# Reciprocal roots of the layer norms on GpSimd as powers of -1/2, and a shared last normalisation

**Profile.** One profiled execution on the slowest core, in us unless ns is written; L12 is line 12 of the kernel. 1 busy time (PEld: TensorE's weight loads), 2 busy tenths in 40 slices (PEclk: granted clock), 3 DMA queues, 4 the chain that ended last, 5 costly groups with the idle time before them and its releaser, 6 DMA issues. The chain is left out here.

```text
span 568.3 us, 12429 instructions; the slowest of 8 cores (562.9 to 568.3 us)
## 1 busy us (share of the span) xinstructions
PE 537.6 (95%) x4648; PEld 219.5 (39%) x4648; DVE 463.1 (81%) x766; ACT 390.7 (69%) x773; POOL 205.8 (36%) x338
## 2 busy tenths in 40 slices
PE   4999879999999999999999999999979899999994
PEld 2647622123232323232323232323235566565662
DVE  2677869899999999999999999992357876796565
ACT  1476500599999999999999999998754564252322
POOL 9343610022354245524642354324402233223330
PEclk9897965599999999999999999999999999999999
DMA  8532940548765875587658755841010000001001
GB/s 220 155 112 91 130 88 2 90 83 119 100 104 100 118 95 108 96 125 101 113 106 130 99 110 114 119 88 47 2 48 2 1 0 2 2 1 37 1 2 37
DMA packets 36530, 44.05 MB, mean 78 GB/s; under 512 B 8467, under 2 KB 27061, under 8 KB 36470
## 3 DMA queue, kind: packets, MB, share of 16 engines
q1 hardware_dynamic: 35830, 42.62, 42.3%
q10 hardware_dynamic: 640, 0.64, 0.5%
HBM read 34.14 MB, written 6.59 MB: 72 GB/s over the span
## 5 line engine op out<-in xcount | busy, mean ns | idle before, releaser
L1087 DVE TENSOR_REDUCE mx<-s 128x1 f32<-128x1024 f32 x256 | 296.1, 1216 | 9.5 <-PE s L1236 7.8
L1066 ACT ACTIVATE pt<-s 128x512 f32<-128x512 f32 x512 | 273.4, 599 | 17.3 <-PE s L1252 14.1
L1236 PE MATMUL s<-ka,qa 64*128 64x512 f16 x512 | 167.7, 407 | 5.3 <-DMA qa<-em 4.0
L1278 PE MATMUL acc<-pt,v 128*32 128x256 f32 x2048 | 164.5, 393 | 0.7
L1252 PE MATMUL s<-qa,ka 64*128 64x512 f16 x512 | 158.7, 386 | 0.1
L1278 PEld LDWEIGHTS acc<-pt,v 128*32 128x32 f32 x2048 | 40.9, 108 | 98.2 <-ACT pt L1066 70.7
L1252 PEld LDWEIGHTS s<-qa,ka 64*128 64x128 f16 x512 | 35.5, 93 | 103.8 <-ACT pt L1066 71.1
L1933 PE MATMUL gu<-x_hi,gu_w 128*128 128x512 f16 x232 | 73.6, 378 | 0.0
L1505 POOL TENSOR_TENSOR h_lo<-hh,h_hi 128x512 f16<-128x512 f32 x31 | 35.9, 1160 | 97.0 <-ACT h_hi L1557 97.0
L1596 ACT ACTIVATE sg<-gu 128x512 f32<-128x512 f32 x31 | 18.5, 596 | 71.3 <-PE gu L1933 68.7
L928 POOL TENSOR_TENSOR mb<-mfull,down 128x8 f16<-128x8 f32 x16 | 3.5, 222 | 135.3 <-DVE mfull L1091 135.3
(11 more groups left out here) (298 smaller groups left out, 610.3 us busy)
## 6 DMA issues: line engine op xcount, KB each, us to landing
qa<-s_q SPq DMA_DIRECT2D x96, 128.0 KB, 4.4
ka<-s_k SPq DMA_DIRECT2D x96, 64.0 KB, 4.8
qa<-em SPq DMA_DIRECT2D x134, 16.0 KB, 1.8
s_k<-parts SPq DMA_DIRECT2D x8, 256.0 KB, 2.2
s_wide<-em SPq DMA_DIRECT2D x15, 128.0 KB, 6.1
qa<-s_wide SPq DMA_DIRECT2D x30, 64.0 KB, 4.6
gu_w<-in_gate SPq DMA_DIRECT2D x15, 128.0 KB, 5.1
gu_w<-in_up SPq DMA_DIRECT2D x15, 128.0 KB, 4.9
```

The costliest lines, as they stand in the source:

```text
L1066: nc.scalar.activation(pt[:, tile % PTS], s2[:, entry % RINGS], ACT.Exp, scale=1.0 / SCORE_UNIT).then_inc(s2_free, 1)
L1087: nc.vector.reduce_max(mx[:, h % TINY, tq, half:half + 1], s1[:, entry % 2].rearrange("p a k -> p (a k)"), AX_X).then_inc(s1_free, 1)
L1236: mm = nc.tensor.matmul(s1[:, entry % 2, w % 2], qa[0:ROWS, h % 2, kc, tq * P:(tq + 1) * P], ka[0:ROWS, h % 2, kc * CHUNK:(kc + 1) * CHUNK ...
L1278: last = nc.tensor.matmul(acc[i * VW:(i + 1) * VW, h % 2], v[:, h, k], probs, start=(k == 0), stop=(k == KT - 1))
```

**Starting point.**

- median of 3 runs: 569.27 us (569.2 to 578.26)
- profiled execution: 570.11 us; span of its slowest core 568.3 us
- spans of the eight cores: 562.9 to 568.3 us
- busy over the span: PE, DVE, ACT, POOL: 95%, 81%, 69%, 36%
- 448 to 471 us: PE, DVE, ACT, POOL busy: 23.00, 18.02, 13.89, 8.43 us
- 503 to 512 us: PE, DVE, ACT, POOL busy: 9.00, 7.73, 6.16, 2.55 us
- 559 to 568 us: PE, DVE, ACT, POOL busy: 1.47, 6.17, 2.23, 1.22 us
- ScalarE's table loads in the experts' stage: 10, of 1283 ns each
- GpSimd's wait for ScalarE's high halves (`h_hi`): 97.0 us over 30 waits

**Reference program.**

```python
def _layernorm(x, axis=-1, eps=1e-05):
    m = jnp.mean(x, axis=axis, keepdims=True)
    v = jnp.var(x, axis=axis, keepdims=True)
    return (x - m) / jnp.sqrt(v + eps)

# X is 4 x 2048 x 256; attention over selected 32 x 32 blocks, 16 heads
x = _layernorm(x + attention(x))
# routed experts (top 2 of 16, 15 with weights, the 16th passes x on) and a shared expert
for e in range(15):
    y = silu(flat @ gate[e]) * (flat @ up[e]) @ down[e]
    routed = routed + combine[:, e:e + 1] * y
shared = silu(causal_conv3(h)) * (h @ shared_up) @ shared_down
x = _layernorm(x + shared + routed)
```

**Modification.** The square root on ScalarE and the reciprocal on VectorE are replaced by two instructions of GpSimd: epsilon is added to the variance, and the sum is raised to the power -0.5 against a tile of constants. ScalarE loses its loads of the square root's table and the way back to silu's. For the last chunk's back norm, VectorE makes -mean x root of the first 256 tokens in one small instruction (`shifted`), ScalarE normalises those tokens as root x ysum + shifted, and VectorE normalises the other 256 as before. Each half has its own semaphore for its store. At the end of the attention ScalarE loads silu's table instead of the square root's.

```diff
-                nc.scalar.activation(neg[:], identity[:, 0:1], ACT.Sqrt)
+                nc.scalar.activation(neg[:], identity[:, 0:1], ACT.Silu)
...
-                    sp.wait_ge(end_y, i + 1)
+                    sp.wait_ge((end_y, end_y2)[i], 1)
...
             # GpSimd
+                def root(dst, var):
+
+                    roots[0] += 1
+                    rows, count = dst.shape
+                    nc.gpsimd.tensor_scalar(veps[0:rows, roots[0] - 1, 0:count], var, EPS_LN, None, ALU.add).then_inc(added, 1)
+                    pool.wait_ge(added, roots[0])
+                    nc.gpsimd.tensor_tensor(dst, veps[0:rows, roots[0] - 1, 0:count], minus_half[0:rows, 0:count], ALU.pow).then_inc(rooted, 1)
+
+                roots = [0]
+                nc.gpsimd.memset(minus_half[:], -0.5).then_inc(consts, 1)
+                pool.wait_ge(consts, 2)
+
+                pool.wait_ge(var1, 1)
+                root(rstd[:, 0], mv[:, 0, :, 1])
+                root(hstd[:, 1:2], hmv[:, 1:2])
                 for n in range(LAST):
...
+                    if n == NORMALISE_AT - 1:
+                        pool.wait_ge(var1, 2)
+                        root(rstd[:, 0], mv[:, 0, :, 1])
+                    if n == ITEMS + FINISH - 1:
+                        pool.wait_ge(var2, 1)
+                        root(rstd[:, 1], mv[:, 1, :, 1])
                     pool.wait_ge(h_hi_ready, n + 1)
...
+                for i in range(2):
+                    js = slice(i * HALF_J, (i + 1) * HALF_J)
+                    pool.wait_ge(end_var, i + 1)
+                    root(rstd[:, 1, js], mv[:, 1, js, 1])
...
             # ScalarE
-                def root(var, ready, done, count, s):
-                    preload(ACT.Sqrt)
-                    act.wait_ge(ready, count)
-                    nc.scalar.activation(std[:, s], var, ACT.Sqrt, bias=eps[:, 0:1]).then_inc(done, 1)
-                    if count > 1 or s:
-                        preload(ACT.Silu)
...
-                end_roots()
+                for j in range(HALF_J):
+                    act.wait_ge(end_shift, 1)
+                    scaled = nc.scalar.activation(y[:, (QCH - 1) % 2, j], ysum[:, (QCH - 1) % 2, j], ACT.Identity,
+                                                  bias=shifted[:, j:j + 1], scale=rstd[:, 1, j:j + 1])
+                scaled.then_inc(end_y, 1)
...
             # VectorE, normalise and end_normalise
-                    nc.vector.reciprocal(rstd[:, which], std[:, which]).then_inc(seq, 1)
+                    dve.sem_inc(seq, 1)
...
-                        dve.wait_ge(end_std, i + 1)
-                        nc.vector.reciprocal(rstd[:, 1, js], std[:, 1, js]).then_inc(end_steps, 1)
-                        dve.wait_ge(end_steps, 4 + i + 1)
+                        dve.wait_ge(rooted, 2 * QCH + i + 1)
+                        if i == 0:
+
+                            nc.vector.scalar_tensor_tensor(shifted[:], mv[:, 1, js, 0], -1.0, rstd[:, 1, js], ALU.mult, ALU.mult).then_inc(end_shift, 1)
+                            continue
                         for j in range(i * HALF_J, (i + 1) * HALF_J):
                             last = nc.vector.tensor_scalar(y[:, s, j], ysum[:, s, j], mv[:, 1, j, 0:1], rstd[:, 1, j:j + 1],
                                                            ALU.subtract, ALU.mult)
-                        last.then_inc(end_y, 1)
+                        last.then_inc(end_y2, 1)
```

More of the change, by code:

```diff
@@ L1399, in ffn @@
         SHARED_AT = (5, 7, 9, 11, 13)
-        TAKE_AT, VARIANCE_ROOT_AT, NORMALISE_AT = 5, 6, 7
+        TAKE_AT, NORMALISE_AT = 5, 7
         sh_w = sb("sh_w", [P, TAPS + 2, D])
@@ L1415, in ffn @@
         mv = sb("mv", [P, 2, TJ, 2])
-        std = sb("std", [P, 2, TJ])
+        shifted = sb("shifted", [P, TJ // 2])
         rstd = sb("rstd", [P, 2, TJ])
@@ L1437, in ffn @@
         turned, hi_half, xt_half, route_ready = (sem(n) for n in ("turned", "hi_half", "xt_half", "route_ready"))
-        halo_std, halo_seq, halo_norm, halo_turned, halo_x_ready = (
-            sem(n) for n in ("halo_std", "halo_seq", "halo_norm", "halo_turned", "halo_x_ready"))
+        halo_seq, halo_norm, halo_turned, halo_x_ready = (sem(n) for n in ("halo_seq", "halo_norm", "halo_turned", "halo_x_ready"))
         silu_done, h_ready, yd_ready, yd_free = (sem(n) for n in ("silu_done", "h_ready", "yd_ready", "yd_free"))
-        var1, std1, var2, std2 = (sem(n) for n in ("var1", "std1", "var2", "std2"))
+        var1, var2, rooted = (sem(n) for n in ("var1", "var2", "rooted"))
+        added = sem("added")
+        veps, minus_half = sb("veps", [P, 6, TJ]), sb("minus_half", [P, TJ])
         x1_ready, xt_ready, logit_ready, exp_done = (sem(n) for n in ("x1_ready", "xt_ready", "logit_ready", "exp_done"))
         y_ready = sem("y_ready")
-        end_silu, end_h, end_hi, end_lo, end_yd, end_steps, end_var, end_std, end_y = (
-            sem(n) for n in ("end_silu", "end_h", "end_hi", "end_lo", "end_yd", "end_steps", "end_var", "end_std", "end_y"))
+        end_silu, end_h, end_hi, end_lo, end_yd, end_steps, end_var, end_shift, end_y, end_y2 = (
+            sem(n) for n in ("end_silu", "end_h", "end_hi", "end_lo", "end_yd", "end_steps", "end_var", "end_shift", "end_y", "end_y2"))
         router_in, shared_in = sem("router_in"), sem("shared_in")
@@ L1518, in preload @@
                     nc.scalar.activation(next(spare), eps[:], function)
-                def root(var, ready, done, count, s):
-                    preload(ACT.Sqrt)
-                    act.wait_ge(ready, count)
-                    nc.scalar.activation(std[:, s], var, ACT.Sqrt, bias=eps[:, 0:1]).then_inc(done, 1)
-                    if count > 1 or s:
-                        preload(ACT.Silu)
-                def front_ln(ch, s):
-                    root(mv[:, 0, :, 1], var1, std1, ch + 1, 0)
                 def first_turn():
@@ L1574, in end_item @@
                         nc.scalar.activation(h_hi[:, LAST % HRING, part], hh[:, LAST % 2, part], ACT.Copy).then_inc(end_hi, 1)
[L1576 to L1582, removed]
                 def chunk(ch, s, nxt):
@@ L1600, in chunk @@
                             h_first(ch * ITEMS + e - 1)
-                        if ch and e == FINISH:
-                            root(mv[:, 1, :, 1], var2, std2, ch, 1)
                         if ch == 0 and e in SHARED_AT:
                             split_shared(SHARED_AT.index(e))
-                        if nxt and e == VARIANCE_ROOT_AT:
-                            front_ln(ch + 1, 1 - s)
                         if nxt and e == TURN_AFTER:
@@ L1610, in chunk @@
                             front_exp(ch + 1)
-                front_ln(0, 0)
-                nc.scalar.activation(hstd[:, 0:1], hmv[:, 1:2], ACT.Sqrt, bias=eps[0:HALO, 0:1]).then_inc(halo_std, 1)
                 preload(ACT.Silu)
@@ L1652, in front_b @@
                 def front_b(ch, s, base):
-                    dve.wait_ge(std1, ch + 1)
+                    dve.wait_ge(rooted, 1 + 2 * ch)
                     normalise(x1[:, s], xin[:, s], 0, base + 3, x1_ready)
@@ L1669, in halo_ln @@
                 def halo_ln():
-                    dve.wait_ge(halo_std, 1)
-                    nc.vector.reciprocal(hstd[:, 1:2], hstd[:, 0:1]).then_inc(halo_seq, 1)
+                    dve.wait_ge(rooted, 2)
+                    dve.sem_inc(halo_seq, 1)
                     dve.wait_ge(halo_seq, 1)
@@ L1762, in finish @@
                 def finish(ch):
-                    dve.wait_ge(std2, ch + 1)
+                    dve.wait_ge(rooted, 2 * QCH)
                     normalise(y[:, ch % 2], ysum[:, ch % 2], 1, QCH * FRONT + 2 * ch + 2).then_inc(y_ready, 1)
```

**After the run.** Change in run time: +0.56%.

The kernel became slower: 573.41 us median against 570.09 us (20 runs each), ratio 1.0056 with a 95% interval of 1.0036 to 1.0076, so 2.1 to 4.3 us. The forecast was 569.4 us, in a range of 568.5 to 570.9 us.

The account below looks back on a forecast made before the run. TensorE was taken to set the pace between the experts' first and last item, so only the two norms standing alone count. Start, middle and end sum to about 0 (0.1 us less to 0.3 more): 569.4 us, range 568.5 to 570.9.

Parts of the forecast that it names:

- The price of the power: GpSimd's power in the norms: at least 0.20 us by a two-tensor 128x8 row, twice that allowed.
- a power of 1 us: Side case for GpSimd's power at the norms that stand alone: it would cost 1.3 us together.
- The start: First variance to first normalisation: 0.58 us becomes 0.7 to 0.9 us, so 0.1 to 0.3 us lost.
- The middle counts 0: Two norms between items: TensorE sets the pace, GpSimd's 97.0 us of waits hold two small instructions per norm; 0 us.
- The end wins 0 to 0.2 us: Last norm, second half's variance to its normalisation: 0.92 us becomes 0.7 to 0.9 us, ScalarE normalising the first half.
- a little delay through the first store's issue: At the end, ScalarE's half finishes near 565.0, so its store's issue holds back the second store a little.
- The addition on GpSimd: Epsilon added to the variance ahead of the power: about 0.24 us.
- removing ScalarE's table loads: Experts' stage: four loads of 1283 ns go, but ScalarE waits for TensorE after nearly every item; buys nothing.

**Why the prediction was wrong.**

**The main cause.** Raising four elements a partition to the power -0.5 takes GpSimd 1.04 us, two elements 0.72 us, and that power stood on the path in three places: ahead of the first item, between two items, and behind the last. With a plain product in its place, 0.20 us long, and all else kept, the kernel took 0.03% more than the old one (ratio 1.0003, interval 0.9989 to 1.0016) instead of 0.56%.

**The price of the power (wrong).** The prediction took it from a product of two small tensors on GpSimd, 0.20 us, and allowed 0.4. It did name a power of 1 us, with 1.3 us for the whole kernel, but as a side case; even that was short of the 2.2 us found, not least because it left out the middle's 0.48. The start was forecast to lose 0.1 to 0.3 us and lost 1.10: 0.58 us between variance and normalisation became 1.68. A row of the same engine and a like size but another operation gave only a lower bound, and the likeliest time and the range were put near it. The Trainium skill, GPSIMD Engine Reference, section "Engine selection", puts GpSimd at about half of VectorE's speed for elementwise work with two inputs. This trace roughly agrees for differences and products of 128x512: 1.16 us on GpSimd against 0.69 on VectorE, a factor of 1.7. The power took five times GpSimd's own product of the same size.

**The middle counts 0 (wrong).** The prediction compared GpSimd's total waiting time, 97 us, with two small instructions. What counts is where they stand in its program. The root of the first chunk's back norm stood ahead of the low half (the f16 remainder that TensorE's down product needs) of the item running beside it. That low half could have begun 0.5 us before the variance was there; behind the wait came 1.3 us of root, and TensorE waited 0.37 us. All cores lost 0.48 us. With the root one item later, the stretch from the first silu to the last product took 132.5 us instead of 133.05, even a little less than the 132.57 of the old kernel. That 0.06 us is all that ScalarE's lost table loads can have bought there.

**The end wins 0 to 0.2 us (wrong).** It lost 0.31 us up to the last normalisation and 0.35 us behind it. The second half is normalised 1.23 us after its variance instead of 0.92: its own power takes 0.71 us, and it begins 0.1 us late because the first half's power still holds GpSimd. With a product in the power's place the wait was 0.62 us. The first half's store is issued 0.4 us ahead of the last normalisation's end instead of 0.8, behind its own power and ScalarE's 1.09 us for two tiles. That the shorter lead is what makes the second store end 0.35 us later is argued; no run changed it alone. With start and middle undone and this end kept, the kernel took 0.12% more than the old one (interval -0.02% to 0.25%). The term was mis-sized by the power again. The sum allowed for a little delay through the first store's issue; the issue of the second was not delayed, and what was lost lay between that issue and its end.

**The clock (not foreseen).** The steady losses sum to 2.2 us, 0.39%, and the measured 0.56% contains them in its interval. The mean over the cores, instead of the slowest one, rose by 2.5 us (2.1 to 2.8), where the profiled execution accounts for 2.1 us. So little is left for the clock on a typical core, but single cores are hit. TensorE makes warm-up products while the first norm is done. Where they ran at 2.4 GHz, it now stands still for 1.5 us between them and the first transposes (0.42 us before). On one of these four cores the clock then fell to 1.2 GHz for the first item, 1.19 us lost; the same happened on one of four such cores, 1.1 us lost, in the kernel with only the middle root moved. In the five profiles with a stop of 0.4 to 0.7 us it happened on none of the 18 cores whose warm-up ran at 2.4 GHz. Shortening the warm-up in the old kernel made a stop of 0.9 to 1.5 us and slowed seven of eight cores in the first item by 0.6 to 1.3 us: on three the clock fell 1.5 to 2.3 us after the transposes had begun, on four it had been low in the warm-up already and was still low. Putting only the first root back on ScalarE gave back 0.37% (0.6 to 3.6 us by the intervals), which can be the wait's 1.1 us alone. The Trainium skill, TensorE: Matmul & The Clock Gate, section "What's actually happening", says the gate is set by how busy TensorE has been recently; by that rule a longer stall ahead of real work can cost more than its length, and the traces agree. How much of the 0.56% it makes up stays open: the intervals of the runs are wider than the difference between 0.39% and 0.56%.

**What held.** The time stayed within 2%, which had a chance of 0.97. The addition on GpSimd took the 0.24 us it was given, and removing ScalarE's table loads bought next to nothing between items. The 569.4 us and the upper bound of 570.9 us were too low.

**What to carry to other kernels.**

Price an operation by a row of that operation: a power is not a product, and where no row has it, the range must hold several times the neighbour's time. Moving work to an idle engine is free only if its place in that engine's program is behind what other engines already wait for; total idle time says nothing of that. Where a step stands alone between two busy stretches of TensorE, every 0.1 us of it counts, unless something else ends later still (here a slow warm-up on three of eight cores), and a longer stall can also cost the clock.

**What the runs showed of the hardware.**

- GpSimd's power: 1041 ns for 128x4, 716 ns for 128x2, 697 ns for 2x1, against 201, 194 and 341 ns for a product of the same shapes. In the powers two elements more cost 0.33 us.
- ScalarE's scaled and shifted copy of 128x256, two in a row with scale and bias from memory: 1.09 us, where two silus of the same size took 0.66 us.
- In the kernel before, the warm-up products themselves ran partly at 1.2 GHz on three of eight cores (4.2 to 4.4 us instead of 2.75) and delayed the first item by 0.73 us; after the change the longer wait hides this, so these cores lost 0.36 us at the start instead of 1.10.
